# Up products of the feed-forward experts with stationary weights from DRAM, and the mixing product as 64-column pairs

### Which function is being tuned?

```python
def _L0_cond_ref(...):            # router, top 2 of 8 experts, gelu, plus a shared expert
    ...
def _L0_ffn_ref(x, Wr, br, W1, b1, W2, b2):
    probs = jax.nn.softmax(jnp.einsum('bsh,he->bse', x, Wr) + br, axis=-1)
    top_p, top_i = jax.lax.top_k(probs, K)          # K = 2, E = 8
    ...
    h = jax.nn.relu(jnp.einsum('bsh,ehd->bsed', x, W1) + b1)    # W1: (8, 256, 512)
    y = jnp.einsum('bsed,edh->bseh', h, W2) + b2                # W2: (8, 512, 256)
    return jnp.einsum('bseh,bse->bsh', y, cw)
def _L1_cond_ref(Efou, y, weight):
    w = scale * weight[:, :, :, 0] * y[:, None, :]
    w = w * jax.lax.rsqrt(jnp.sum(w * w, axis=2, keepdims=True) + 1e-08)
    E = Efou.reshape(b, in_f, img_size)
    return jnp.einsum('boi,bil->bol', w, E).reshape(b, img_size, out_f)
def _L1_ffn_ref(x, W1, b1, W2, b2):                # W1, W2 rounded to -1, 0, 1
    return relu(x @ Wq1.T + b1) @ Wq2.T + b2       # 256 -> 1024 -> 256
x = x + _L0_ffn_ref(_L0_cond_ref(x, cond_1024, ...), ...)
x = x + _L1_ffn_ref(_L1_cond_ref(x, cond_1024, ...), ...)
```

### What does the change do?

The up product of the feed-forward experts is turned round: the weights are stationary and the tokens stream, in 24 matmuls of 128 columns, so the hidden tile comes out with its features on partitions. The transposes of the hidden tile go; the bias is one value per partition and is added by ScalarE with the relu (four operations a tile), and VectorE makes both parts of the split. The split up weights are written to DRAM by the first stage, and SyncE fetches those of a tile's expert (0.5 MB) into a ring of four. Gathers and scatters are unrolled and take their indices straight from the table. The conditional experts keep their products; their scatters take indices in the same way, and the side loads are issued earlier. The mixing product is made by 24 matmuls of 64 stationary columns, two that write the two halves of the partitions one after the other, and the normalise step is one operation over 128 partitions.

```diff
-    norm_d = dram("norms", (BATCH, D))
+    norm_d = dram("norms", (2, BATCH, P))
     x1_d = dram("residual", (N, D))
+    w1_d = nc.dram_tensor("up_weights", (E, P, 2, KC, HF), H).ap()
...
-        W1f = sb("W1f", [P, 2, E, KC, HF], H)
-        W1f_hi, W1f_lo = W1f[:, 0], W1f[:, 1]
...
+        def cond_experts(src, dst, up_hi, up_lo, down_hi, down_lo, side):
...
+                        for t in range(SLOT_TILES):
+                            pool.wait_ge(y_done, ready(t))
                             pool.indirect_dma_start(
...
+                                out=dst, out_offset=bass.IndirectOffsetOnAxis(ap=scatter_idx[:, t:t + 1], axis=0),
+                                in_=yo[:, t % UNROLL, :], in_offset=None).then_inc(y_out[t % UNROLL], 16)
...
+                        pipeline(sp, SLOT_TILES, [(0, load)], warm=UNROLL,
+                                 after_warm=lambda: side["sync"](sp))
...
+        def ffn_experts(src, dst, up_d, down_hi, down_lo, b1_all, b2_all, opening, closing):
+            HC = HF // P
...
+                xg = psb("ffn_xg", [P, UNROLL, D], F)
+                up_w = psb("ffn_up_w", [P, UNROLL, 2, KC, HF], H)
...
+                with nc.Block() as block:
+                    @block.gpsimd
+                    def _(pool):
+                        def gather(t):
+                            if t >= UNROLL:
+                                pool.wait_ge(x_posed, t + 1)
+                            pool.indirect_dma_start(
+                                out=xg[:, t % UNROLL, :], out_offset=None, in_=src,
+                                in_offset=bass.IndirectOffsetOnAxis(ap=gather_idx[:, t:t + 1], axis=0),
+                            ).then_inc(x_in[t % UNROLL], 16)
+                        def scatter(t):
+                            pool.wait_ge(y_done, ready(t))
+                            pool.indirect_dma_start(
+                                out=dst, out_offset=bass.IndirectOffsetOnAxis(ap=scatter_idx[:, t:t + 1], axis=0),
+                                in_=yo[:, t % UNROLL, :], in_offset=None).then_inc(y_out[t % UNROLL], 16)
+                        for s in range(SLOT_TILES + 9):
+                            if s < SLOT_TILES:
+                                gather(s)
+                            if s >= 9:
+                                scatter(s - 9)
...
+                    @block.sync
+                    def _(sp):
+                        def load_up(c):
+                            e = load_expert(mybir.EngineType.SP, c.t)
+                            if not isinstance(c.t, int) or c.t >= UNROLL:
+                                sp.wait_ge(up_done, c.t + (-1))
+                            sp.dma_start(up_w[:, c.slot], up_d[bass.ds(e, 1)].rearrange(
+                                "o p a k n -> (o p) a k n")).then_inc(up_in[c.slot], 16)
+                        pipeline(sp, SLOT_TILES, [(0, load_up)], warm=UNROLL)
+                    @block.tensor
+                    def _(pe):
...
+                        def up(c):
+                            b = c.slot % 2
+                            pe.wait_ge(up_in[c.slot], (c.turn + 1) * 16)
+                            pe.sem_inc(pe_passed, 1)
+                            pe.wait_ge(xlo_done, ready(c.t))
+                            pe.wait_ge(act_done, free(c.t))
+                            for hc in range(HC):
+                                cols = slice(hc * P, (hc + 1) * P)
+                                for kc in range(KC):
+                                    wh, wl = up_w[:, c.slot, 0, kc, cols], up_w[:, c.slot, 1, kc, cols]
+                                    MM(up_ps[b][:, cols], wh, xb_hi[:, b, kc, :], start=(kc == 0), stop=False)
+                                    MM(up_ps[b][:, cols], wh, xb_lo[:, b, kc, :], start=False, stop=False)
+                                    last = MM(up_ps[b][:, cols], wl, xb_hi[:, b, kc, :], start=False,
+                                              stop=(kc == KC - 1))
+                            last.then_inc(up_done, 1)
+                        def down(c):
+                            b = c.slot % 2
+                            e = load_expert(mybir.EngineType.PE, c.t)
+                            pe.wait_ge(hlo_done, ready(c.t))
+                            pe.wait_ge(y_done, free(c.t))
...
+                        pipeline(pe, SLOT_TILES, [(5, up), (3, pose_x), (7, down)],
+                                 unroll=2 * UNROLL, slots=UNROLL)
+                    @block.scalar
+                    def _(act):
...
+                        def relu(c):
+                            b = c.slot % 2
+                            e = load_expert(mybir.EngineType.Activation, c.t)
+                            act.wait_ge(up_done, ready(c.t))
+                            act.wait_ge(hlo_done, free(c.t))
+                            for hc in range(HC):
+                                cols = slice(hc * P, (hc + 1) * P)
+                                last = nc.scalar.activation(
+                                    hs[:, b, cols], up_ps[b][:, cols], ACT.Relu,
+                                    bias=b1_all[:, bass.ds(e, 1), hc:hc + 1].rearrange("p o n -> p (o n)"))
+                            last.then_inc(act_done, 1)
+                        opening["scalar"](act)
+                        act.sem_inc(x_posed, UNROLL)
+                        for s in (up_done, down_done):
+                            act.sem_inc(s, 2)
+                        pipeline(act, SLOT_TILES, [(3, x_high), (5, relu)])
+                    @block.vector
+                    def _(dve):
...
+                        def h_high(c):
+                            b = c.slot % 2
+                            dve.wait_ge(act_done, ready(c.t))
+                            dve.wait_ge(down_done, free(c.t))
+                            VCOPY(flat(hb_hi, b), hs[:, b, :]).then_inc(hhi_done, 1)
+                        def h_low(c):
+                            b = c.slot % 2
+                            dve.wait_ge(hhi_done, c.t + 1)
+                            TT(flat(hb_lo, b), hs[:, b, :], flat(hb_hi, b), ALU.subtract).then_inc(hlo_done, 1)
+                        def result(c):
+                            b = c.slot % 2
+                            e = load_expert(mybir.EngineType.DVE, c.t)
+                            dve.wait_ge(down_done, ready(c.t))
+                            if not isinstance(c.t, int) or c.t >= UNROLL:
+                                dve.wait_ge(y_out[c.slot], c.turn * 16)
+                            TT(yo[:, c.slot, :], y_ps[b],
+                               b2_all[:, bass.ds(e, 1), :].rearrange("p o n -> p (o n)"),
+                               ALU.add).then_inc(y_done, 1)
+                        for s in (xlo_done, act_done, hlo_done, y_done):
+                            dve.sem_inc(s, 2)
+                        opening["vector"](dve)
+                        pipeline(dve, SLOT_TILES, [(3, x_low), (6, h_high), (6, h_low), (8, result)], warm=UNROLL)
+                        closing(dve)
...
-                          (W1f_hi, W1f_lo, KC * HF), (W2f_hi, W2f_lo, HF // P * D)):
+                          (None, None, KC * HF), (W2f_hi, W2f_lo, HF // P * D)):
...
+            w1_split = asb("w1_split", [P, 2, 2, KC, HF], H)
...
+                    def store_w1(c):
+                        sp.wait_ge(exp_lo, c.t + 1)
+                        sp.dma_start(w1_d[bass.ds(c.t, 1)].rearrange("o p a k n -> (o p) a k n"),
+                                     w1_split[:, c.slot]).then_inc(w1_out[c.slot], 16)
...
+                                if j == 2:
+                                    act.wait_ge(w1_out[c.slot], (c.turn + 1) * 16)
...
-        b1_all, b2_all = lsb("b1_all", [P, E, HF], F), lsb("b2_all", [P, E, D], F)
+        b1_all, b2_all = lsb("b1_all", [P, E, HF // P], F), lsb("b2_all", [P, E, D], F)
...
-                for t, w in ((b1_all[:], b1f.partition_broadcast(P)), (b2_all[:], b2f.partition_broadcast(P)),
+                for t, w in ((b1_all[:], b1f), (b2_all[:], b2f.partition_broadcast(P)),
...
-                        sp.dma_start(norm_d, nrm[:]).then_inc(nrm_out, 16)
+                        sp.dma_start(norm_d.rearrange("h b j -> b h j"),
+                                     nrm[:].rearrange("b (h j) -> b h j", h=2)).then_inc(nrm_out, 16)
...
-            experts(cond_d, z_d, W1f_hi, W1f_lo, W2f_hi, W2f_lo, HF, b1_all, b2_all,
+            ffn_experts(cond_d, z_d, w1_d, W2f_hi, W2f_lo, b1_all, b2_all,
...
-                in_W1f = room(W1f[:].rearrange("p a e k n -> p (a e k n)"))
-                x1b = in_W1f("x1b", [P, UNROLL * 2, P], F).rearrange("p (u b) d -> p u b d", b=2)
-                back = in_W1f("back", [P, UNROLL, D], F)
+                x1b = esb("x1b", [P, UNROLL, 2, P], F)
+                back = esb("back", [P, UNROLL, D], F)
...
-                                for bb in range(2):
```

(70 more changed lines are left out.)

131 lines of the change are left out of this document (71 added, 60 removed).

### Where does the old version spend its time?

The page is one execution under the profiler, slowest core; times in us unless marked ns, Lnnn a source line. Parts: engine busy times, 40 slices in busy tenths (PEclk is TensorE's granted clock), DMA queues, the critical chain, the costliest instruction groups (busy, mean ns, idle before and its releaser), DMA issues. The chain is left out here.

```text
span 909.2 us, 21993 instructions
## 1 busy us (share of the span) xinstructions
PE 719.7 (79%) x5348; PEld 532.4 (59%) x5349; DVE 610.7 (67%) x1467; ACT 383.5 (42%) x917; POOL 404.2 (44%) x454
## 2 busy tenths in 40 slices
PE   4598999927999996144249999999999348878888
PEld 1244656715777775133237777777777226767776
DVE  2786767823566564466876777777776558898895
ACT  4543334313555453344012322223333047777785
POOL 0037777721445445333024666565564354444440
PEclk9799999958999999555559999999999769999999
DMA  7985675547344443598011222222222145656562
GB/s 263 407 312 197 211 251 196 203 128 274 115 124 137 127 131 101 176 283 272 12 29 59 81 81 81 79 82 79 81 78 76 63 141 148 179 179 180 175 180 82
DMA packets 102129, 137.54 MB, mean 151 GB/s; under 512 B 13969, under 2 KB 85457, under 8 KB 100177
## 3 DMA queue, kind: packets, MB, share of 16 engines
q1 hardware_dynamic: 85520, 89.62, 30.4%
q0 software_dynamic: 16000, 45.11, 15.3%
q10 hardware_dynamic: 576, 2.43, 0.8%
HBM read 83.56 MB, written 53.54 MB: 151 GB/s over the span
## 5 line engine op out<-in xcount | busy, mean ns | idle before, releaser
L382 POOL DMA_INDIRECT ffn_xg<-cond_out,ffn_gi x72 | 69.5, 965 | 114.0 <-DVE ffn_gi L527 67.7
L391 POOL DMA_INDIRECT cond_experts_out<-cond_yo,cond_si x72 | 69.3, 963 | 94.9 <-DVE cond_yo L567 93.2
L743 POOL DMA_INDIRECT cond_slots_in<-xrow,row_idx x64 | 75.6, 1181 | 36.0 <-POOL row_idx L738 26.2
L391 POOL DMA_INDIRECT ffn_experts_out<-ffn_yo,ffn_si x72 | 74.0, 1028 | 32.8 <-issue 19.5
L503 ACT ACTIVATE ffn_hb_hi<-bank 128x512 f16<-128x512 f32 x72 | 43.0, 597 | 96.4 <-PE bank L464 81.5
L476 PE MATMUL bank<-W2f_hi,ffn_hb_hi 128*128 x288 | 78.5, 273 | 0.5 <-DVE ffn_yo L564 0.5
L1379 PE MATMUL bank<-V_q,u_hi 128*128 128x256 f16 x256 | 59.2, 278 | 24.5 <-DVE u_lo L1504 24.5
L478 PE MATMUL bank<-W2f_lo,ffn_hb_hi 128*128 x288 | 78.5, 273 | 0.0
L477 PE MATMUL bank<-W2f_hi,ffn_hb_lo 128*128 x288 | 78.5, 273 | 0.0
L544 DVE TENSOR_TENSOR ffn_hs<-bank,b_all 128x512 f32<-128x512 f32 x72 | 49.8, 692 | 39.5 <-PE bank L456 39.5
L552 DVE SCALAR_TENSOR_TENSOR ffn_hb_lo<-bank,ffn_hb_hi 128x512 f16<-128x512 f32 x72 | 49.8, 692 | 20.3 <-ACT ffn_hb_hi L503 20.3
(11 more groups left out here) (248 smaller groups left out, 2225.5 us busy)
## 6 DMA issues: line engine op xcount, KB each, us to landing
stage<-in_wexp SPq DMA_DIRECT2D x8, 1536.0 KB, 6.9
cond_slots_in<-ys SPq DMA_DIRECT2D x18, 512.0 KB, 9.7
cond_xg<-cond_slots_in SPq DMA_DIRECT2D x72, 128.0 KB
y<-cond_experts_out POOLq DMA_DIRECT2D x32, 256.0 KB, 4.7
z<-ffn_experts_out SPq DMA_DIRECT2D x64, 128.0 KB, 2.3
hidden<-in_xT SPq DMA_DIRECT2D x8, 512.0 KB, 5.6
xrow<-in_x SPq DMA_DIRECT2D x32, 128.0 KB, 2.3
shared_out<-ys SPq DMA_DIRECT2D x32, 128.0 KB, 1.9
```

The lines of the kernel that those rows point to most:

```text
L382: pool.indirect_dma_start(out=xg[:, c.slot, :], out_offset=None, in_=src, in_offset=bass.IndirectOffsetOnAxis(ap=gi[:, c.slot, :], axis=0) ...
L391: pool.indirect_dma_start(out=dst, out_offset=bass.IndirectOffsetOnAxis(ap=si[:, c.slot, :], axis=0), in_=yo[:, c.slot, :], in_offset=None ...
L743: pool.indirect_dma_start(out=xs_d, out_offset=bass.IndirectOffsetOnAxis(ap=row_idx[:, u, k:k + 1], axis=0), in_=xrow[:, u, :], in_offset= ...
```

### How long did it take before?

| what | value |
|---|---|
| time, median of 3 runs | 908.99 us (908.15 to 909.69) |
| profiled execution, its time and its span | 910.85 us, 909.2 us |
| busy: TensorE, VectorE, ScalarE, GpSimd | 719.7, 610.7, 383.5, 404.2 us |
| feed-forward experts, 480 to 690 us: busy TensorE, VectorE, ScalarE, GpSimd | 210.00, 149.26, 63.47, 123.28 us |
| the same: granted TensorE clock, DMA share, GB/s | 1.00, 0.25, 79 |
| final stage, 745 to 900 us: busy TensorE, VectorE, ScalarE, GpSimd | 128.48, 133.82, 118.54, 62.83 us |
| the same: granted TensorE clock, DMA share, GB/s | 0.99, 0.57, 166 |

### What was expected?

The prediction took TensorE to pace the expert stage, and TensorE's wait for VectorE's u_lo to matter in the final stage. Gains were subtracted as 909 - 24 - 13 - 1 = 871 us, range 850 to 900 us.

### Did it help?

Run time went down by 2.6%.

The changed kernel takes 886.58 us in the median (882.81 to 888.01, 4 runs) beside 908.57 us of the kernel before on the same chip: a ratio of 0.9743, 95% interval 0.9715 to 0.9771, or some 23 us less (21 to 26). The ratio is an estimate from all runs of both kernels, so it differs a little from the quotient of the two medians, which lie 22 us apart. The forecast was 871 us, a gain of 38 us, with a range of 850 to 900 us. The profiled execution of the changed kernel is its fastest, 882.81 us with a span of 881.1 us, so the two traces differ by 28 us, and the stages of the traces add up to more than the gain in the time.

A forecast was written before the change was run, and what follows sets the result against it.

The forecast's parts named there:

- Direction: Whole kernel: faster at a chance of 0.82, same 0.04, slower 0.14.
- both large terms of the sum: Gains of 24 us for 72 feed-forward expert tiles and 13 us for 32 final-stage tiles.
- Feed-forward experts, forecast 24 us: Expert stage, paced by TensorE: 0.33 us gained a tile, taken between 0.29 and 0.41 us, 24 us for 72 tiles.
- The matmul term: Expert up products: 24 matmuls stay near 1.32 us a tile with loads hidden, or take 1.44 us at 0.06 us each.
- the sentence that the weights are fetched up to four tiles ahead: Expert stage: the weights, 0.5 MB a tile, are fetched up to four tiles ahead; no time was added for them.
- Final stage, forecast 13 us: Final stage: one normalise operation of about 0.43 us replaces four taking 1.15 us; 0.4 us gained a tile, 13 us for 32.
- the choice of the limit: Final stage, 5.0 us a tile: TensorE waits for VectorE's u_lo; unpaired mixing matmuls would make TensorE the limit near 4.8 us.
- Smaller bias load and dropped index copies, forecast 1 us: Smaller bias load and dropped index copies together give about 1 us.
- The writing of the split weights, forecast hidden: First stage: writing the split weights to DRAM hides behind its matmuls.
- The forecast's way to a slower kernel, 935 us: Exposed loads, 0.08 us a matmul: 14 us lost in experts, 13 us in final stage; about 935 us; slower 0.14.

### Why the time fell by 23 us and not by 38

The main cause of the gain is the feed-forward stage: the up products with stationary weights leave the hidden tile ready for the down product, so four float32 transposes (0.44 us of TensorE's 3.26 us a tile, in a stage where TensorE was busy for 210 of 210 us) are gone. In the trace its 72 tiles take 212.4 us in place of 229.2 us, 17 us less. With that part alone the kernel took 895.8 us beside 910.1 us, a ratio of 0.9872 (0.9819 to 0.9925; 7 to 16 us), and its stage was 14.6 us shorter. Direction and range (850 to 900 us) held, the range because it was wide: both large terms of the sum were too large, and only a small one too small.

- **Feed-forward experts, forecast 24 us, 17 us in the trace.** The matmul term was right, even cautious: 24 matmuls of 128 columns with loads of their own take 1.34 us, 0.056 us each, where I allowed up to 0.06 us. A tile in which TensorE has no idle time takes 2.88 us; 72 of these would have gained 25 us on the mean of 3.23 us before. The step that failed is the sentence that the weights are fetched up to four tiles ahead, by which the fetch cost nothing. Fetching far ahead did hide the wait for the weights, for which TensorE never waited, but not the traffic: the DMA share of the stage rose from 0.25 to 0.85, and the mean tile is 2.99 us, 0.11 us above the undisturbed one. With half the weight bytes the share was 0.55, the tile 2.92 us and the time 879.3 us (ratio 0.9683, 0.965 to 0.9715; 0.0060 of 909 us, 5.5 us below the changed kernel). At least 0.07 of the 0.11 us is thus shown to be the traffic. The traces show where it comes in: VectorE reads the number of the tile's expert before it adds the last bias, this read took 0.31 us in the median before, 0.60 us after and 0.35 us with half the bytes, and the down product of a later tile waits for that addition. The steps of TensorE that follow a read of under 0.4 us take 2.89 us in the mean, those that follow one of over 0.6 us 3.10 us (9 and 29 of 59 reads in the changed kernel). A run with the read moved or dropped was not made, so this last link is read from the traces and not tried.
- **Final stage, forecast 13 us, 4.6 us in the trace.** Here the step that failed is the choice of the limit: I read VectorE's four operations of the normalise step, and TensorE's wait for u_lo (the low part of the hidden tile of the quantised feed-forward, made by VectorE), as what sets the pace. The normalise step did fall by 0.73 us a tile as forecast, though VectorE kept only about 0.3 us of that, since u_lo (two a tile, 0.76 to 0.93 us in the mean) and the modulation xm (0.68 to 0.78 us) took longer. But the pace is set by SyncE, which issues eight transfers a tile in both kernels: in the middle of the stage it goes from one tile's first load to the next's in 5.15 us before and in 5.10 us after, with next to no wait. Most of the 4.6 us was gained in the first half of the tiles; with the mixing part undone the time was 4 us (by the medians) to 8 us (by the ratios) higher, and the intervals leave 3 to 14 us. With the norm loads no longer awaited together with the others the time was 876.6 us, but the middle of the stage still took 5.07 us a tile. With the store of the result issued by ScalarE as well, seven issues in place of eight, it took 4.47 us a tile and the whole kernel 869.5 us (ratio 0.9576, 0.953 to 0.9622); TensorE was then busy throughout. One issue less thus gave 0.6 us a tile, where 0.73 us less work for VectorE had given 0.05. So some 15 us (0.9743 to 0.9576 of 909 us) lay in the issues and in the waits for loads and not in the arithmetic. The 5.0 us a tile from which the sum started were already set by SyncE's issues; these were in the trace of before, as SPq in the chain of waits, and the sum left them out.
- **Smaller bias load and dropped index copies, forecast 1 us.** The conditional experts, whose products are the same, are 5 us shorter in the trace. The index copies are not it: with them put back the stage takes the same 144.0 us and the kernel 884.7 us. With the 2 MB load put back as well, the stage takes 146.8 us, beside 143.5 to 144.6 us in seven traces without it; so about half of the 5 us is shown to be that load. In the kernel before, two tiles started 6.03 us apart early in this stage; that the load delayed the slot tiles' own loads is the likely way, and the other half stays open. In the whole time the difference cannot be seen (ratios 0.9732 and 0.9741).
- **The writing of the split weights, forecast hidden.** The first conditional tile starts at 202.4 us, beside 201.8 us before. In the traces of the experiments, all of which also write them, it starts between 203.1 and 207.5 us, so this may cost a few us; it was not tried alone.
- **The forecast's way to a slower kernel, 935 us** by weight loads that show and mixing matmuls that do not overlap, did not come: matmuls of 128 columns, and pairs of those with 64 stationary columns, started every 0.056 us, where 256 columns took 0.109 us and 512 columns 0.215 us before.

### What carries over to other kernels?

Before an arithmetic saving is summed, count for its stage what the queue that issues the transfers does per tile: if the issues fill the tile, the stage goes at their pace, and an operation saved elsewhere only makes the engines wait. A prefetch ring hides latency, not traffic: set its bytes beside what the DMA engines already move, and look for what else in the stage gets slower, which here was not a transfer that anyone waited for but a short read of a number that stood in the chain between the engines. Turning a product round to get its result already transposed is worth it when the matmuls stay at the rate of their columns, which 128-column matmuls with a load each did here.

### What did the runs show of the hardware?

- Two matmuls of 64 stationary columns that write different halves of the partitions overlap: the 24 of a tile start 0.056 us apart a pair, and from the first of them to the next product it is 0.80 us, beside 0.65 us for the six of 256 columns before (0.109 us each). The Trainium skill, "TensorE: Matmul & The Clock Gate", "Part 3: Packing small matmuls — row/col tiling", says that small matmuls placed in different tiles of the array run at the same time; the trace agrees. The timeline of the changed kernel, in pairs of equal weights:

```profile
793.10 0.25 PE L1433 MATMUL bank<-WT_hi,xm_hi 128*64 128x128 f16 x2
793.18 0.22 PE L1433 MATMUL bank<-WT_lo,xm_hi 128*64 128x128 f16 x2
793.24 0.22 PE L1433 MATMUL bank<-WT_hi,xm_lo 128*64 128x128 f16 x2
793.29 0.22 PE L1433 MATMUL bank<-WT_hi,xm_hi 128*64 128x128 f16 x2
...
793.90 0.28 PE L1448 MATMUL bank<-zT_hi,V_q 128*128 128x256 f16 x1
```

- One transfer whose source is two blocks, each repeated 64 times, made a stage slower than two transfers of one block each: other transfers of the stage landed after 4.6 to 5.2 us in place of 2.4 us. The Trainium skill, "DMA: Bandwidth & Descriptors", section "Why a DMA increments its semaphore by 16 and not by 1", says that a transfer runs on the largest number of engines, at most 16, that divides the slowest dimensions of both its sides. By that rule the merged load, whose slowest source dimension is 2, would run on two engines, an estimate; the late landing agrees with it, but no run here shows the engines one by one.
- VectorE's u_lo took 0.69 us in the median before and 0.88 us after, with the same shapes, while GpSimd's xm_lo rose from 0.67 to 0.76 us; with the store moved u_lo was back at 0.69 us. Where no elementwise operation of GpSimd ran beside it, u_lo took at most 0.69 us in both kernels (44 of 64 times before, 12 of 64 after); in the other cases its median was 0.93 and 1.06 us. The Trainium skill, "SBUF — State Buffer", section "SBUF: two separate sides", describes a port pair that the two engines share and that one holds for a whole operation. The durations fit that, but it was not tried apart.
- VectorE's read of one number of a table in SBUF took 0.31 us in the median with a DMA share of 0.25, 0.35 us with a share of 0.55, and 0.50 to 0.61 us in the eight traces with the full fetch of weights (0.85 in the changed kernel). ScalarE's reads of the same table took 0.28 us in the median in all nine traces that have them, with half the bytes and with all. Why VectorE's get longer is open.
